# Query and key stacks of two batches built by pattern matmuls instead of through DRAM, with useless matmuls at the first start and before the experts

**Trace summary.** How to read it: one execution, slowest core, us unless ns; L and a number is a source line. 1 busy time by engine, 2 the same in 40 slices (tenths; PEclk the granted TensorE clock), 3 DMA queues, 4 the chain that set the end, 5 groups by cost and what they waited for, 6 DMA issues and landing times. The chain is left out here.

```text
span 793.5 us, 13029 instructions
## 1 busy us (share of the span) xinstructions
PE 685.2 (86%) x4561; PEld 534.5 (67%) x4561; DVE 445.9 (56%) x971; ACT 280.5 (35%) x639; POOL 191.0 (24%) x226
## 2 busy tenths in 40 slices
PE   6578997787789899998998998688998799999993
PEld 5346554454456788887887887445555588888882
DVE  1243566748765654563564465253552367777777
ACT  3014634934414451460370342112344422222220
POOL 4011001302101531450350332112110223343421
PEclk9579998879999999999999999896998989999998
DMA  5996710010000101110020001873530001111101
GB/s 191 208 307 157 179 26 2 1 34 1 1 1 1 28 11 35 30 42 1 8 68 0 1 2 40 200 159 81 121 81 2 1 9 52 40 59 40 40 20 53
DMA packets 36893, 46.25 MB, mean 58 GB/s; under 512 B 4336, under 2 KB 28784, under 8 KB 36848
## 3 DMA queue, kind: packets, MB, share of 16 engines
q1 hardware_dynamic: 36336, 45.52, 21.9%
q10 hardware_dynamic: 512, 0.13, 0.1%
HBM read 31.81 MB, written 13.63 MB: 57 GB/s over the span
## 5 line engine op out<-in xcount | busy, mean ns | idle before, releaser
L1563 DVE TENSOR_REDUCE nmx<-pS 128x4 f32<-128x1024 f32 (+1 forms) x48 | 58.7, 1224 | 107.6 <-PE pS L520 107.5
L1294 ACT ACTIVATE pbuf<-pTO 128x1024 f32<-128x1024 f32 x48 | 49.1, 1024 | 108.2 <-PE pTO L540 108.1
L1137 POOL TENSOR_TENSOR pbuf<-pbuf,rinv 128x512 f32<-128x512 f32 x48 | 50.0, 1042 | 150.2 <-DVE rinv L1606 150.2
L1284 ACT ACTIVATE pbuf<-pS,nmax 128x128 f32<-128x128 f32 (+1 forms) x128 | 52.4, 418 | 91.8 <-DVE nmax L1600 91.7
L1143 POOL TENSOR_TENSOR rstd<-veps,mhalf 128x2 f32<-128x2 f32 x24 | 16.8, 699 | 210.4 <-DVE veps L1628 210.4
L1401 ACT ACTIVATE sg<-pS 128x512 f32<-128x512 f32 x34 | 20.3, 597 | 104.6 <-PE pTO L748 52.5
L936 PEld LDWEIGHTS pG<-wr,hid 128*128 128x128 f32 x408 | 53.3, 191 | 5.0 <-issue 2.5
L936 PE MATMUL pG<-wr,hid 128*128 128x256 f32 x408 | 54.4, 283 | 2.2 <-DVE X L1976 2.2
L1976 DVE SCALAR_TENSOR_TENSOR X<-pG,cwe,X 128x256 f32<-128x256 f32 x136 | 56.2, 475 | 0.0
L889 PE MATMUL pG<-stk,qr 128*128 128x512 f32 x192 | 51.6, 407 | 4.4 <-DVE prT L1779 2.2
L748 PE MATMUL pS<-XTr,wr 128*128 128x512 f32 x204 | 54.5, 403 | 0.0
(11 more groups left out here) (202 smaller groups left out, 1454.7 us busy)
## 6 DMA issues: line engine op xcount, KB each, us to landing
stk<-qk_stacks SPq DMA_DIRECT2D x64, 192.0 KB, 4.7
wqkv<-in_wexp SPq DMA_DIRECT2D x17, 384.0 KB, 3.0
qk_stacks<-kr SPq DMA_DIRECT2D x8, 512.0 KB, 4.8
qk_stacks<-qr SPq DMA_DIRECT2D x8, 512.0 KB, 3.8
ww<-in_wwide SPq DMA_DIRECT2D x8, 512.0 KB, 3.6
qk_stacks<-kr SPq DMA_DIRECT2D x8, 256.0 KB, 3.9
qk_stacks<-qr SPq DMA_DIRECT2D x8, 256.0 KB, 2.7
X<-in_x SPq DMA_DIRECT2D x4, 256.0 KB, 2.9
```

Of the source, the lines that this page charges most:

```text
L1137: pool.tensor_tensor(v, v, rinv[:, u % N_P, 0:n].unsqueeze(2).broadcast_to(list(v.shape)), ALU.mult).then_inc(normed.sem, 1)
L1284: e = act.activation(dst[:, h, :], src[:, h, :], ACT.Exp, bias=nmax[:, u % N_P, h:h + 1], accum_out=rsum[:, u % N_P, h:h + 1])
L1294: act.activation(pexp[:, n % N_E, :, :], pTT[:, :, :], ACT.Exp).then_inc(n_exp.sem, 1)
L1563: dve.reduce_max(dst, pSS[:, :, :].rearrange("p e (h k) -> p e h k", h=4 if kind == "first" else 2), AX.X, negate=True).then_inc(n_max.sem, 1)
```

**Starting point.**

- median of three runs: 795.32 us (794.38 to 806.41)
- the profiled execution: time, span: 795.52 us, 793.5 us
- PE busy: 685.2 us (86%)
- DVE, ACT, POOL busy: 445.9, 280.5, 191.0 us
- mean granted TensorE clock: 0.933
- first score of the first sublayer starts: 24.60 us
- first turned score of the first sublayer starts: 51.09 us
- first score of the fifth sublayer starts: 507.45 us
- the gate's matmuls start: 631.16 us
- batch 0's query remainder (POOL L1171) ends: 13.75 us
- copy of one 128x512 bank of `pG` on DVE (L1654): 0.68 us

**Reference program.**

```python
x = _layernorm(x + _L0_attn_ref(x, ...))    # 16 heads of 16 channels, causal
x = _layernorm(x + _L0_xattn_ref(x, ctx))   # softmax of a normalised similarity
x = _layernorm(x + _L0_ffn_ref(x, ...))     # ternary weights
x = _layernorm(x + _L1_attn_ref(x, ...))    # "wide": 16 query heads of 128, 4 groups
x = _layernorm(x + _L1_xattn_ref(x, ctx))   # 16 heads of 16 channels again
x = _layernorm(x + _L1_ffn_ref(x, ...))     # 16 experts, top 4, and a shared one

# the attention with narrow heads (sublayers 1 and 5)
scores = einsum('bhqd,bhkd->bhqk', q, k) * 16 ** -0.5      # causal mask
out = einsum('bhqk,bhkd->bhqd', softmax(scores), v)
```

**Patch.** Batches 0 and 1 of each narrow sublayer no longer go through DRAM. Four pattern matrices `rows` (queries and keys, each for the rounded part and the remainder), made once at the start from the identity, copy 32 channels of `qr` or `kr` to the 96 stack rows that they belong to: two matmuls of 512 columns for one of four banks, eight for the keys of a batch and eight for its queries. ACT copies the key banks into `stk`, adding the row of ones through its bias, and DVE copies the query banks. The DMA that wrote the rows of ones goes. Batches 2 and 3 still go through DRAM. The early work of batch 1 begins five steps later (EARLY 3 becomes 8), so that its pattern matmuls fall at steps 1 and 2, between scores. `fill_tail` gets two more stretches of useless matmuls: three a step from step -6 to 12 of the first sublayer, and two a step from step 64 to the end of the fifth.

```diff
@@ -53,7 +53,7 @@
 N_E = 4
 T_LAG = 13
 SH = T_LAG + 2
-EARLY = (0, 3, 15, 27)
+EARLY = (0, 8, 15, 27)
 KQ, KT = 3 * HD, 3 * HD + 1
 
 
@@ -127,7 +127,9 @@
         prob, probT, pexp = pbuf[:, 0:N_P, :], pbuf[:, N_P:N_P + N_PT, :], pbuf[:, :, :].rearrange("p (n e) k -> p n e k", e=2)
         nmx = sb("nmx", [P, 2, 2, 4, 2])
         mT = sb("mT", [NH, 2, P], F32R)
-        ones = sb("ones", [NH, P], F32R)
+        fold = sb("fold", [P, 32])
+        rows = sb("rows", [P, 2, 2, P], F32R)
+        one_row = sb("one_row", [P, 1])
         ou = sb("ou", [P, 512])
         orv = sb("orv", [P, 16])
         aq = sb("aq", [P, 2, D])
@@ -232,7 +234,7 @@
         ld = {k: sem("loaded_" + k) for k in ("xb0", "xb1", "xb2", "xb3", "k", "q", "v", "bqk", "bv", "a0", "x1", "ctx", "f", "w", "x2", "e",
                                               "wqk", "wv", "wo", "exp0", "exp1")}
         consts = sem("consts")
-        ones_set = [sem(f"stack{r}_ones_set") for r in range(2)]
+        rows_made = sem("row_patterns")
         vn_zeroed = sem("values_zeroed")
         gfull = [sem(f"general{n}_full") for n in range(3)]
         gread = [sem(f"general{n}_read") for n in range(3)]
@@ -367,6 +369,17 @@
 
             return BATCHES_AT[sub] // 2 + b // 2
 
+        DIRECT = (0, 1)
+        COPIES = {"q": ((0, 2), (1,)), "k": ((0, 1), (2,))}
+
+        def of_channels(b, w, c):
+
+            return stk[:, slot(b), w, :, :].rearrange("p (m c) s -> p m c s", m=2)[:, :, c, :]
+
+        def stores(sub):
+
+            return BATCHES_AT[sub] // B + 1
+
         def half_at(sub, b, half):
 
             return 2 * (BATCHES_AT[sub] + b) + half
@@ -505,8 +518,12 @@
             def max_scores(sub, b, j):
 
                 half, kind = S_KINDS[j]
-                if j % 3 == 0:
-                    pe.wait_ge(stacked[slot(b)][half], 64 * (slot_uses(sub, b) + 1))
+                if j % 3 == 0 and b in DIRECT:
+                    for which in ("k", "q"):
+                        for j4 in range(4):
+                            result(pe, "rows", sub, b, which, j4)
+                elif j % 3 == 0:
+                    pe.wait_ge(stacked[slot(b)][half], 64 * stores(sub))
                 pe.wait_ge(n_max.sem, n_max.free(pair_at(sub, b, j), 1))
                 v = [by_head(pS[e], kind) for e in range(2)]
                 for e in range(2):
@@ -542,6 +559,21 @@
                                       start=False, stop=True, skip_group_check=True)
                 a.then_inc(n_turn.sem, 1)
 
+            def replicate(sub, b, which):
+
+                n = BATCHES_AT[sub] + b
+                pe.wait_ge(qk_low, 2 * n + (1 if which == "k" else 2))
+                if n == 0 and which == "k":
+                    pe.wait_ge(rows_made, 4)
+                src = kr if which == "k" else qr
+                for c in range(4):
+                    bank, g = take("rows", sub, b, which, c)
+                    for part in range(2):
+                        a = pe.matmul(bank[:, :].rearrange("p (m s) -> p m s", m=2),
+                                      rows[32 * c:32 * c + 32, 1 if which == "k" else 0, part, :],
+                                      src[32 * c:32 * c + 32, b % 2, :, part, :], start=part == 0, stop=part == 1)
+                    a.then_inc(gfull[g], 1)
+
             def weighted_values(sub, b, half):
 
                 if half == 0:
@@ -608,6 +640,14 @@
                     if s == 0:
                         pe.wait_ge(oread.sem, oread.done(G * 8 - 1))
                     times = 3
+                elif sub == 0 and -6 <= s < T_LAG:
+                    if s == -6:
+                        pe.wait_ge(consts, 7)
+                    times = 3
+                elif sub == 4 and s >= 64:
+                    if s == 64:
+                        pe.wait_ge(n_out.sem, n_out.done(4 * B - 1))
+                    times = 2
                 else:
                     times = 0
                 for _ in range(times):
@@ -761,6 +801,9 @@
                         project(sub, b, "k")
                     if o == -9:
                         project(sub, b, "q")
+                    for at, which in ((-7, "k"), (-6, "q")):
+                        if o == at and b in DIRECT:
+                            replicate(sub, b, which)
                 for b, o in tasks(sub, s):
                     if o == 5:
                         project_values(sub, b)
@@ -805,7 +848,7 @@
                     at = pair(sub, s)
                     if at is not None:
                         if sub == 0 and s == 0:
-                            pe.wait_ge(consts, 10)
+                            pe.wait_ge(consts, 9)
                         if sub == 4 and s == 0:
                             pe.wait_ge(exped.sem, exped.done(G * UW - 1))
                         max_scores(sub, *at)
@@ -972,30 +1015,13 @@
                 sp.dma_start(queries[:, :, 0:2].rearrange("p m x s -> p m (x s)"),
                              qr[:, b % 2, :, :, :].bitcast(F32).rearrange("p m x s -> p m (x s)")).then_inc(q_out[b % 2], 16)
 
-            def ones_row(b):
-
-                sp.wait_ge(consts, 8)
-                for e in range(2):
-                    sp.dma_start(stk[64 * e + KQ:64 * e + KT, slot(b), 1, :, :].bitcast(F32)
-                                 .rearrange("p h (t k) -> p (h t) k", t=2), ones[:, :].bitcast(F32)).then_inc(ones_set[slot(b)], 16)
-
             def load_stacks(sub, b, half):
 
                 n = BATCHES_AT[sub] + b
-                if b >= 2:
-                    sp.wait_ge(n_turn.sem, n_turn.done(pair_at(sub, b - 2, 3 * half + 2)))
-                elif half == 0:
-                    if sub == 4:
-                        if b == 0:
-                            sp.wait_ge(w_used, G)
-                        else:
-                            for batch in range(B):
-                                wide_full(sp, "last", G - 1, "out", batch)
-                        ones_row(b)
-                    sp.wait_ge(ones_set[slot(b)], BATCHES_AT[sub] // B * 32 + 32)
+                sp.wait_ge(n_turn.sem, n_turn.done(pair_at(sub, b - 2, 3 * half + 2)))
                 if half == 0:
-                    sp.wait_ge(k_out[b % 2], 32 * slot_uses(sub, b) + 32)
-                    sp.wait_ge(q_out[b % 2], 32 * slot_uses(sub, b) + 32)
+                    sp.wait_ge(k_out[b % 2], 32 * stores(sub))
+                    sp.wait_ge(q_out[b % 2], 32 * stores(sub))
                 prs = slice(4 * half, 4 * half + 4)
                 for w in (1, 0):
                     src = qkd[n, w].rearrange("(pr e d) x s -> e (d x) pr s", e=2, d=HD)
@@ -1007,14 +1033,11 @@
 
                 for s in range(start, end):
                     for b, o in early(s):
-                        if o == -6:
+                        if o == -6 and b not in DIRECT:
                             store_stacks(sub, b)
-                        if o == -5 and b < 2:
-                            load_stacks(sub, b, 0)
-                            load_stacks(sub, b, 1)
                     for b, o in tasks(sub, s):
                         for half in range(2):
-                            if o == 6 * half - 5 and b >= 2:
+                            if o == 6 * half - 5 and b not in DIRECT:
                                 load_stacks(sub, b, half)
 
             def load_group_qk(g):
@@ -1042,8 +1065,6 @@
             load(X[:, 2:4, :], x[:, 2:4, :], "xb1")
             load(wqkv[:, :, 2 * D:3 * D], w[:, :, 2 * D:3 * D], "v")
             load(bv[:, :], t["bv"].partition_broadcast(P), "bv")
-            for b in range(2):
-                ones_row(b)
             for b in range(2, B):
                 load(X[:, 2 * b:2 * b + 2, :], x[:, 2 * b:2 * b + 2, :], f"xb{b}")
             stream(0, -6, 0)
@@ -1124,8 +1145,6 @@
             pool.tensor_copy(identb[:, :], ident[:, :]).then_inc(consts, 1)
 
             pool.wait_ge(consts, 7)
-            pool.memset(ones[:, :].bitcast(F32), 1.0).then_inc(consts, 1)
-            pool.wait_ge(consts, 8)
             pool.memset(mhalf[:, :], -0.5).then_inc(consts, 1)
             pool.iota(iota[:, :], pattern=[[1, E]], base=0, channel_multiplier=0,
                       allow_small_or_imprecise_dtypes=True).then_inc(consts, 1)
@@ -1325,8 +1344,11 @@
                 n = BATCHES_AT[sub] + b
                 if sub == 4 and b < 2:
                     act.wait_ge(w_used, G)
-                if slot_uses(sub, b) > 0:
-                    act.wait_ge((q_out if which == "q" else k_out)[b % 2], 32 * slot_uses(sub, b))
+                if b not in DIRECT:
+                    for c in range(4):
+                        full(act, "rows", sub, b - 2, which, c)
+                elif sub == 4:
+                    act.wait_ge((q_out if which == "q" else k_out)[b % 2], 32 * stores(0))
                 if n > 0:
                     act.wait_ge(qk_low, 2 * n - (1 if which == "k" else 0))
                 bank, g = full(act, which, sub, b)
@@ -1339,6 +1361,21 @@
```

(47 more changed lines are left out.)

**Forecast.** PE was taken to bound all three places, by its order, its waits or a halved clock. Gains of 1.5, 1 and 3.5 us gave 795.3 - 6 = 789.3 us; predicted 789.5 us, range 784 to 797.

**Outcome.** The edit cost 1.4% of the run time.

The changed kernel took 806.85 us (801.52 to 810.17, four runs) beside 794.85 us; the ratio is 1.014 with a 95% interval of 1.007 to 1.021. It is slower by 11 to 12 us. That is within 2%, to which the prediction gave 0.93, but the time is 10 us outside the range of 784 to 797 us. The profiled execution took 810.17 us with a span of 807.4 us, 13.9 us more than the span before.

A forecast was written before the change was run, and what follows sets the result against it.

The forecast's parts named there:

- The first sublayer: From the start through the stretch behind the turned scores: losses and recovered clock were to net a gain of 1.5 us.
- the first score would not start earlier: First sublayer: batch 0's stack near 17 us, but batch 1's work and 18 useless matmuls behind it; score at 25 us.
- the price of the other 39 useless matmuls: First sublayer, after the first score: 9.6 us, half in idle gaps; with bank waits, outweighs some 5 us of clock savings.
- 3 to 4 us given back behind the turned scores: First sublayer, stretch from 51 us at clock 0.50: should run nearer full clock and give back 3 to 4 us.
- The fifth sublayer: Its entry: PE's 5.96 us DMA wait goes, score about 1.5 us earlier, most soon taken back; gain 1 us.
- The forecast's other point: Fifth sublayer's entry: batch 1's query copies push batch 2's normalisation on DVE, taking back most of the 1.5 us.
- The tail: Before the experts: useless matmuls in gaps from 621 us keep the clock up; 4.5 us saved, 1 paid, gain 3.5 us.
- The sum: Whole kernel: the three places together save 6 us, from 795.3 to 789.3 us.
- The strongest way to the other side: First maxima delayed, PE idle for DMA, clock falls there and in the tail: costs 3 + 1 us, 799 us; no own chance.

The follow-up runs named there:

- both edits: The changed kernel without the useless matmuls at the first start and with batch 1's early work at its old steps: 786.84 us, ratio 0.989 to the kernel before.

**Why the prediction was wrong.**

**The main cause.** The change built the stacks of batches 0 and 1 with extra matmuls on TensorE (pattern matmuls), started the early work of batch 1 five steps later and added useless matmuls at the start. With that, useless matmuls and work of batch 1 stood in TensorE's order in two places where it had only waited for the stacks before, and they took longer than the wait. Taking the useless matmuls at the first start out and moving batch 1's normalisation, transposes and projections back five steps, with the pattern matmuls left as they are, brought the kernel to 786.84 us (ratio to the kernel before 0.989, interval 0.984 to 0.995), where the changed kernel had 806.85 us (ratio 1.014). Both parts are needed: without the useless matmuls alone the kernel took 800.28 us (1.006), with batch 1's work moved back alone 798.70 us (1.002). Replacing the trip through DRAM by pattern matmuls is not what made it slower. Two kernels with the useless matmuls of the tail and none added at the start show it: with the stacks through DRAM it took 795.44 us (1.000), with pattern matmuls and batch 1's projections at their old steps 786.84 us (0.989).

**The first sublayer: forecast a gain of 1.5 us, measured a loss of 9.2 us at the first turned score.** That the first score would not start earlier held: batch 0's stack is ready at 18.1 us (forecast near 17 us), and batch 1's transposes and projections and 18 useless matmuls stand behind it (forecast 25 us, measured 27.31 us; the useless ones took 5.96 us instead of 4.4 us, since the first eight took 3.53 us, mostly at half clock). The step that failed is the price of the other 39 useless matmuls: 9.6 us, half of it in idle gaps, paid by a fuller clock, so that 1 to 2 us would be lost up to the turned scores. From the first score to the first turned score it took 33.0 us with them and 27.0 us without, 6.0 us more although the granted clock was 0.84 instead of 0.73; TensorE's idle time in that stretch was 4.8 us with them and 5.4 us without, so almost none of them lay in gaps. Taking all 57 out brought the turned score forward by 8.6 us.

The second part is batch 1's work at its later steps. The prediction priced it at 4.3 us ahead of the first score and took it as given; it did not ask what leaving it where it was, amid the waits for batch 0's parts, would give. Moved back, it brought the turned score forward by 5.5 us. The forecast also had 3 to 4 us given back behind the turned scores. In the 12 us there the clock was 0.58, with 0.50 before, and hardly anything came back. By 138 us in the kernel before (144 us in the changed one) the distance had fallen from 9.2 to 5.8 us, but two traces of unchanged code drift apart by up to 2.9 us in that part, so this is not shown to be the change.

**The fifth sublayer: forecast a gain of 1 us, measured a loss of 8.8 us.** The forecast had the wait for the DMA, 5.96 us, replaced by a short chain, with the score 1.5 us earlier. What it missed is that the early work of batch 1, five steps later, falls behind the last wide output instead of between the last two. VectorE does the normalisation only after the last addition and four query copies (2.48 us), TensorE waits for it (1.71 us), then does transposes, key and query projection in a row, the query projection at 3.78 us because the clock had fallen meanwhile (0.62 in the 11.8 us up to the score). From the last wide output to the first score it took 11.8 us, 7.7 us before, and 3.9 us with batch 1's work moved back and the pattern matmuls in place. Ahead of the last wide output 2.0 us were lost, of which 1.5 us stay with batch 1's work moved back: there the pattern matmuls for batch 0's keys stand. The forecast's other point, that batch 1's query copies push batch 2's normalisation, held: it starts 11.6 us after the first score instead of 9.0 us, and from the first score to batch 0's fourth it took 16.8 us instead of 14.1 us, and 16.3 us with both edits. In that last kernel the entry as a whole, from batch 0's query projection to its fourth score, took 29.2 us, as in the kernel before: with batch 1's work in its old place the pattern matmuls give 2.2 us up to the first score and take as much behind it, much as the forecast had it.

**The tail: forecast 4.5 us saved and 1 us paid.** The mechanism was right and the size was nearly right: the gate's 32 matmuls took 3.64 us instead of 5.85 us, and from the gate to the end it was 159.1 us instead of 162.3 us, so 3.2 us saved and 0.5 us paid ahead of the gate. With this part alone on the kernel before, the stretch was shorter by the same amount, but the whole did not get measurably faster (795.44 beside 797.03 us, ratio 1.0002, interval 0.997 to 1.003).

**The sum.** +1.5, +1 and +3.5 us were forecast; the two traces show -9.2, -8.8 and +2.8 us, with 1.4 us coming back between the first two. The strongest way to the other side was named with the right kind of cause, useless matmuls that delay the maxima and a wait for DMA that stays, but at 3 us instead of 9 us, and it left out the fifth sublayer. The kernel with both edits gained 8.4 us by its ratio, not far from the 6 us forecast for the change, but by another way: 5.7 us of it are in the first sublayer and none at the entry of the fifth. What moving batch 1's work back does in one sublayer alone was not tried.

**What to carry to other kernels.**

When a wait is removed, look at what else was done in it: work that was done while the data was on its way becomes the path if the schedule moves it later, and the gain is the wait less all of that. Useless matmuls help where they sit in a gap that TensorE has anyway (the last steps before the experts: 2.8 us in the stretch). In front of work that is ready they cost nearly their full length: 18 of them, 4.05 us long at full clock, delayed the first score by 3.9 us. Useful work moved into the gap kept the clock as well: with batch 1's projections there and no useless matmuls, the stretch from 12 to 24.5 us was granted 1.00, and the first score came at 19.94 us instead of 27.31 us.

**What the runs showed of the hardware.**

A profile that shows TensorE busy does not mean full clock. With batch 1's work late, the stretch from 12 to 24.5 us had TensorE busy for 11.51 us and was granted 0.73; with the same pattern matmuls and batch 1's transposes and projections among them it was busy for 10.92 us and granted 1.00. In the changed kernel, the pattern matmuls (32 rows, 512 columns, with waits of 0.3 to 1.3 us between them) were followed by a stretch at 0.5 in several places: useless matmuls at 17.7, 37.1 and 530.3 us started 0.43 us apart. The Trainium skill, "TensorE: Matmul & The Clock Gate", Part 1, gives 426.7 ns from start to start for 512 columns in the cold state, and this case's trace agrees. Which property of the pattern matmuls, their few rows or the waits between them, goes with the lower clock was not tried.

The same instructions also took different times from one execution to the next: the kernel before ran from 791.97 to 808.52 us in 25 runs, and with only the tail changed, one profile of it took 7.3 us longer between the first turned score and the last wide output, nearly half of it in one stretch that took 27.0 instead of 23.6 us and was granted 0.76 instead of 0.86. Differences of 3 us are readable in single traces only where the same instructions repeat to that accuracy, and barely in the medians.
